# Loading indexed weights with register-addressed DMAs instead of gathers through DRAM

## The diff under test

The gathers, the two DRAM arrays and the loads from them are gone. The indices are loaded as one row, engines load them into registers, and each batch row's 32x32 weight is one DMA of 4 KB from the table onto the diagonal. For block 0 SyncE issues the DMAs of groups 0 and 1 and ScalarE those of groups 2 and 3; for block 1 SyncE issues those of three groups and GpSimd those of the last; for the later blocks SyncE issues all. Block 0 is conditioned group by group. The loads of the second part of the up weights, the experts and the down weights change their places, the down weights land in the part of `x_sb` that belongs to the last two blocks, the splits of the up and down weights stand at other places of block 0, the first two up chunks of block 0 are interleaved, and 16 products on the constant tile are left of 26.

```diff
-WARM = 26
+WARM = 16
+SPLIT_DOWN_AT = [(0, 5), (0, 6), (0, 7), (1, 0)]
+LOWER = TILES // 2
...
-        down_raw = result_flat.rearrange("p (c t) -> p c t", c=CH)
...
-        first_dram = nc.dram_tensor("w_first_by_batch", [TILES * Q, C * D], f32, kind="Internal").ap()
-        all_dram = nc.dram_tensor("w_by_batch", [ROWS_B, C * D], f32, kind="Internal").ap()
...
+        down_raw = x_sb[:, GROUPS - CH:GROUPS, :]
...
+        def conditions(engine, group, count):
+            _, values = nc.values_load_multi_w_load_instructions(
+                cond_row[0:1, Q * group:Q * (group + count)], [engine],
+                skip_runtime_bounds_check_because="a condition is an index into the table by the kernel's contract")
+            return values
+
+        def weights_of(row):
+            return cond_w[bass.ds(row, 1), :, :].rearrange("s c d -> (s c) d")
...
         def _(sp):
-            sp.dma_start(cond_col[:, :], cond.rearrange("(b o) -> b o", o=1)).then_inc(cond_landed, 16)
+            sp.dma_start(cond_row[:, :], cond.rearrange("(o b) -> o b", o=1)).then_inc(cond_row_landed, 16)
             sp.dma_start(x_sb[:, groups(0), :], x_rows[:, groups(0), :]).then_inc(x_landed[0], 16)
             sp.dma_start(up_raw[:, :, up_cols(0)], up_rows[:, :, up_cols(0)]).then_inc(up_landed[0], 16)
-
-            sp.wait_ge(first_gathered, 16)
-            sp.dma_start(first_dram, w_first).then_inc(first_written, 16)
-            sp.dma_start(up_raw[:, :, up_cols(1)], up_rows[:, :, up_cols(1)]).then_inc(up_landed[1], 16)
+            sp.wait_ge(cond_row_landed, 16)
+            values = conditions(mybir.EngineType.SP, 0, LOWER)
             sp.wait_ge(wd_zeroed[0], 1)
-            sp.wait_ge(first_written, 16)
-            for q in range(Q):
-                sp.dma_start(wd[C * q:C * q + C, groups(0), D * q:D * q + D], first_by_q[q]) \
-                    .then_inc(wd_landed[0], 16)
+            for n in range(LOWER * Q):
+                g, q = n // Q, n % Q
+                sp.dma_start(wd[C * q:C * q + C, g, D * q:D * q + D], weights_of(values[n])) \
+                    .then_inc(wd_first_landed[g], 16)
             sp.dma_start(eg_raw[:, :, 0:T], expert_w.rearrange("(k p) h -> p k h", p=P)).then_inc(eg_landed, 16)
             sp.dma_start(eg_raw[:, :, T:EG], gate_w.rearrange("(k p) e -> p k e", p=P)).then_inc(eg_landed, 16)
-
-            sp.wait_ge(all_gathered, 16)
-            sp.dma_start(all_dram, w_all).then_inc(all_written, 16)
+            sp.dma_start(up_raw[:, :, up_cols(1)], up_rows[:, :, up_cols(1)]).then_inc(up_landed[1], 16)
+
             sp.dma_start(x_sb[:, groups(1), :], x_rows[:, groups(1), :]).then_inc(x_landed[1], 16)
+            values = conditions(mybir.EngineType.SP, TILES, TILES - 1)
             sp.wait_ge(wd_zeroed[1], 1)
-            sp.wait_ge(all_written, 16)
...
+            for n in range(TILES * Q - Q):
+                g, q = TILES + n // Q, n % Q
+                sp.dma_start(wd[C * q:C * q + C, g, D * q:D * q + D], weights_of(values[n])) \
+                    .then_inc(wd_second_landed[0], 16)
             sp.dma_start(down_raw[:, :, :], down_w.rearrange("(c p) h -> p c h", p=P)).then_inc(down_landed, 16)
...
+            def fetch(j):
+                if TILES * (j + 1) > GROUPS - CH:
+
+                    sp.wait_ge(down_lo_ready, DOWN_PARTS)
                 sp.dma_start(x_sb[:, groups(j), :], x_rows[:, groups(j), :]).then_inc(x_landed[j], 16)
...
+                values = conditions(mybir.EngineType.SP, TILES * j, TILES)
+                for n in range(TILES * Q):
+                    g, q = TILES * j + n // Q, n % Q
+                    sp.dma_start(wd[C * q:C * q + C, g, D * q:D * q + D], weights_of(values[n])) \
+                        .then_inc(wd_landed[j], 16)
...
+            for j in range(2, BLOCKS - 2):
+                fetch(j)
+            store(0)
+            for j in range(BLOCKS - 2, BLOCKS):
+                fetch(j)
+            for j in range(1, BLOCKS - 1):
+                store(j)
...
         def _(pe):
...
+            def conditioning_first():
+                pe.wait_ge(x_landed[0], 16)
+                for g in (0, LOWER):
+                    pe.wait_ge(wd_first_landed[g], 16 * Q)
+                    condition(0, 0, g)
+                    condition(0, 1, g)
+                pe.wait_ge(wd_first_landed[1], 16 * Q)
+                condition(0, 0, 1)
+                pe.wait_ge(wd_first_landed[LOWER + 1], 16 * Q)
+                condition(0, 0, LOWER + 1).then_inc(hid_done, 1)
+                condition(0, 1, 1)
+                condition(0, 1, LOWER + 1).then_inc(hid_done, 1)
...
+            def up(j, c):
+
+                if j == 0 and c == 0:
+                    up_rounded(j, 0)
+                    up_rounded(j, 1)
+                    up_rest(j, 0)
+                elif j == 0 and c == 1:
+                    up_rest(j, 1)
+                else:
+                    up_rounded(j, c)
+                    up_rest(j, c)
...
         def _(act):
...
+            act.wait_ge(consts_ready, 1)
+            act.activation(table_loaded[:, :], minus_half[:, :], ACT.Copy)
+            act.wait_ge(cond_row_landed, 16)
+            values = conditions(mybir.EngineType.Activation, LOWER, LOWER)
+            act.wait_ge(wd_zeroed[0], 1)
+            for n in range(LOWER * Q):
+                g, q = LOWER + n // Q, n % Q
+                act.dma_start(wd[C * q:C * q + C, g, D * q:D * q + D], weights_of(values[n])) \
+                    .then_inc(wd_first_landed[g], 16)
             split_up(0)
-            split_up(1)
+            hidden(0, 0)
+            hidden(0, 1)
             act.wait_ge(eg_landed, 32)
             act.activation(eg_hi[:, :, :], eg_raw[:, :, :], ACT.Copy).then_inc(eg_hi_ready, 1)
-            hidden(0, 0)
-            hidden(0, 1)
...
+                    if j == 0 and c == 1:
+                        split_up(1)
                     rectify(j, c)
-                    if j == 0 and c >= CH - DOWN_PARTS:
-                        split_down(c - (CH - DOWN_PARTS))
+                    if (j, c) in SPLIT_DOWN_AT:
+                        split_down(SPLIT_DOWN_AT.index((j, c)))
...
         def _(pool):
...
-            pool.indirect_dma_start(
-                out=w_first, out_offset=None, in_=table,
-                in_offset=bass.IndirectOffsetOnAxis(ap=cond_col[0:TILES * Q, 0:1], axis=0)) \
-                .then_inc(first_gathered, 16)
-            pool.indirect_dma_start(
-                out=w_all, out_offset=None, in_=table,
-                in_offset=bass.IndirectOffsetOnAxis(ap=cond_col[:, 0:1], axis=0)).then_inc(all_gathered, 16)
             pool.memset(wd[:, TILES:GROUPS, :], 0.0).then_inc(wd_zeroed[1], 1)
+            pool.wait_ge(cond_row_landed, 16)
+            last = 2 * TILES - 1
+            values = conditions(mybir.EngineType.Pool, last, 1)
+
+            pool.wait_ge(wd_first_landed[0], 16 * Q)
+            pool.wait_ge(wd_zeroed[1], 1)
+            for q in range(Q):
+                pool.dma_start(wd[C * q:C * q + C, last, D * q:D * q + D], weights_of(values[q])) \
+                    .then_inc(wd_second_landed[1], 16)
```

More of the change, by code:

```diff
@@ L33, in adaln_ffn @@
     up_rows = up_w.rearrange("(k p) i -> p k i", p=P)
-    table = cond_w.rearrange("s c d -> s (c d)")
     ctx = ExitStack()
@@ L59, in adaln_ffn @@
         wd = sb("wd", [P, GROUPS, P])
-        cond_col = sb("cond_col", [P, 1], i32)
+        cond_row = sb("cond_row", [1, ROWS_B], i32)
+        table_loaded = sb("table_loaded", [P, 1])
         warm = sb("warm", [P, 512], bf16)
@@ L84, in adaln_ffn @@
         up_raw = result_flat.rearrange("p (k i) -> p k i", k=K)
-        down_raw = result_flat.rearrange("p (c t) -> p c t", c=CH)
-        moe_flat = moe[:, :, :, :].rearrange("p a b t -> p (a b t)")
-        w_first = moe_flat[0:TILES * Q, 0:C * D]
-        w_all = moe_flat[:, C * D:2 * C * D]
-        first_dram = nc.dram_tensor("w_first_by_batch", [TILES * Q, C * D], f32, kind="Internal").ap()
-        all_dram = nc.dram_tensor("w_by_batch", [ROWS_B, C * D], f32, kind="Internal").ap()
-        first_by_q = first_dram.rearrange("(g q) (c d) -> q c g d", q=Q, c=C)
-        all_by_q = all_dram.rearrange("(g q) (c d) -> q c g d", q=Q, c=C)
+        down_raw = x_sb[:, GROUPS - CH:GROUPS, :]
         up_ps = [bank(f"up_ps{n}") for n in range(UPB)]
@@ L102, in adaln_ffn @@
         up_landed = [sem(f"up_landed{n}") for n in range(UP_PARTS)]
[L103 to L107, removed]
+        down_landed, eg_landed, ln_landed = map(sem, ("down_landed", "eg_landed", "ln_landed"))
+        cond_row_landed = sem("cond_row_landed")
+        wd_first_landed = [sem(f"wd_landed_group{g}") for g in range(TILES)]
+        wd_second_landed = [sem("wd_second_landed_sp"), sem("wd_second_landed_pool")]
+        wd_landed = {j: sem(f"wd_landed_block{j}") for j in range(2, BLOCKS)}
         result_moved = [sem("result_moved_even"), sem("result_moved_odd")]
@@ L184, in _ @@
```

(66 more changed lines are left out.)

## The computation

```python
w = weights[conditions]                               # (128, 32, 32)
hidden = jnp.einsum('bct,bcd->bdt', x, w)             # x: (128, 32, 256)
logits = jnp.einsum('bsh,he->bse', hidden, gate_w)
routing_weights, _ = jax.lax.top_k(logits, 2)
h = jnp.square(jax.nn.relu(jnp.einsum('bsh,hi->bsi', hidden, up_w)))
y = jnp.einsum('bsi,ih->bsh', h, down_w) \
    + jnp.einsum('bsh,hd->bsd', hidden, expert_weight) * routing_weights.sum(-1, keepdims=True)
mu = y.mean(-1, keepdims=True)
var = jnp.mean(jnp.square(y - mu), -1, keepdims=True)
return x + (y - mu) * jax.lax.rsqrt(var + 1e-5) * ln_gamma + ln_beta
```

## The kernel as it stood

| | before |
|---|---|
| median of three runs | 237.86 us (237.44 to 238.45) |
| the profiled execution, its time and its span | 238.47 us, 236.5 us |
| mean granted clock of TensorE over the span | 0.985 |
| TensorE matmul busy (PE) | 225.8 us, 96% |
| TensorE weight load busy (PEld) | 193.3 us, 82% |
| VectorE busy (DVE) | 147.2 us, 62% |
| GpSimd busy (POOL) | 132.3 us, 56% |
| ScalarE busy (ACT) | 107.2 us, 45% |
| moved by DMA | 15,713 packets, 12.95 MB |

### One profiled run, no edit

The page is one execution under the profiler, slowest core; times in us unless marked ns, Lnnn a source line. Parts: engine busy times, 40 slices in busy tenths (PEclk is TensorE's granted clock), DMA queues, the critical chain, the costliest instruction groups (busy, mean ns, idle before and its releaser), DMA issues.

```text
span 236.5 us, 3575 instructions
## 1 busy us (share of the span) xinstructions
PE 225.8 (96%) x1250; PEld 193.3 (82%) x1250; DVE 147.2 (62%) x376; ACT 107.2 (45%) x184; POOL 132.3 (56%) x120
## 2 busy tenths in 40 slices
PE   7489999999999999999999999999999999999991
PEld 3178887888888888888888888888888988888991
DVE  1254696656667666566666666567666566666785
ACT  2247984554455444544444444544443544444200
POOL 4404877465644675365645675455754665566522
PEclk9959999999999999999999999999999999999999
DMA  5679991000110002000020002000020002000021
GB/s 189 199 231 229 204 346 48 4 1 0 48 43 0 1 0 91 1 0 0 13 79 0 3 0 89 1 3 0 1 89 3 0 0 89 4 0 0 35 79 67
DMA packets 15713, 12.95 MB, mean 55 GB/s; under 512 B 5168, under 2 KB 14896, under 8 KB 15696
## 3 DMA queue, kind: packets, MB, share of 16 engines
q1 hardware_dynamic: 15520, 12.14, 17.2%
q0 software_dynamic: 176, 0.59, 0.8%
HBM read 7.94 MB, written 4.78 MB: 54 GB/s over the span
## 4 chain that ended last, share of the span: by engine, by line
PE 86%; DMA 4%; DVE 3%; POOL 2%; issue 2%; ACT 1%; SPq 1%; POOLq 0%; DVEq 0%
PE up_ps L230 35%; PE down_ps L268 24%; PE down_ps L270 12%; PE hid_ps L217 5%; PE moe_ps L286 3%; PE moe_ps L284 3%; PE moe_ps L285 3%; DMA moe<-in_L_cond_weights_dram,cond_col 1%; POOL sq_lo L471 1%; DMA w_first_by_batch<-moe 1%; DVE down_hl L429 1%; DMA cond_col<-in_itok_B_dram 1%; DMA wd<-w_first_by_batch 1%; PE moe_ps L217 1%; POOL x_sb L480 1%
## 5 line engine op out<-in xcount | busy, mean ns | idle before, releaser
L471 POOL TENSOR_TENSOR sq_lo<-square,sq_hi 128x512 fp32r<-128x512 f32 x64 | 83.7, 1308 | 71.1 <-DVE square L369 70.8
L268 PE MATMUL down_ps<-down_hl,sq_hi 128*128 128x512 f32 x248 | 88.8, 393 | 0.3 <-POOL sq_lo L471 0.3
L270 PE MATMUL down_ps<-down_hl,sq_lo 128*128 128x256 f32 x248 | 69.6, 280 | 0.0
L369 DVE SCALAR_TENSOR_TENSOR square<-up_ps,relu 128x512 f32<-128x512 f32 x64 | 44.0, 687 | 38.3 <-ACT relu L323 38.3
L268 PEld LDWEIGHTS down_ps<-down_hl,sq_hi 128*128 128x128 f32 x248 | 46.5, 188 | 11.3 <-issue 0.7
L323 ACT ACTIVATE relu<-up_ps 128x512 f32<-128x512 f32 x64 | 38.2, 597 | 35.0 <-PE up_ps L230 34.7
L230 PE MATMUL up_ps<-hid_hi,up_hi 128*128 128x512 f32 x128 | 52.5, 410 | 0.0
L230 PE MATMUL up_ps<-hid_hi,up_lo 128*128 128x512 f32 x128 | 50.6, 395 | 0.0
L270 PEld LDWEIGHTS down_ps<-down_hl,sq_lo 128*128 128x128 f32 x248 | 46.7, 188 | 2.3
L325 ACT ACTIVATE sq_hi<-relu 128x512 fp32r<-128x512 f32 x64 | 40.5, 633 | 2.0
L230 PE MATMUL up_ps<-hid_lo,up_hi 128*128 128x512 f32 x128 | 40.0, 394 | 0.0
(11 more groups left out here) (44 smaller groups left out, 207.2 us busy)
## 6 DMA issues: line engine op xcount, KB each, us to landing
x_sb<-in_x_dram SPq DMA_DIRECT2D x8, 512.0 KB, 6.4
out_dram<-result SPq DMA_DIRECT2D x7, 512.0 KB, 2.9
result<-in_L_ffn_up_w_dram SPq DMA_DIRECT2D x2, 512.0 KB, 4.6
result<-in_L_ffn_down_w_dram SPq DMA_DIRECT2D x1, 1024.0 KB, 5.7
w_by_batch<-moe SPq DMA_DIRECT2D x1, 512.0 KB, 3.7
out_dram<-result SPq DMA_DIRECT2D x4, 128.0 KB, 1.7
wd<-w_by_batch SPq DMA_DIRECT2D x4, 96.0 KB, 5.9
eg_raw<-L_ffn_expert_weight_dram SPq DMA_DIRECT2D x1, 256.0 KB, 2.5
```

The costliest lines, as they stand in the source:

```text
L268: pe.matmul(dst[:, :], a_hi, down_hl[:, c, :, :].rearrange("p s t -> p (s t)"), start=(c == 0), stop=False)
L270: mm = pe.matmul(dst[:, T:2 * T], a_lo, down_hl[:, c, 0, :], start=False, stop=(c == CH - 1))
L369: dve.scalar_tensor_tensor(square[:, c % 2, :], up_ps[c % UPB][:, :], 0.0, relu[:, c % 2, :], ALU.max, ALU.mult).then_inc(square_done, 1)
L471: pool.tensor_tensor(sq_lo[:, j % 2, c, :], square[:, c % 2, :], sq_hi[:, j % 2, c, :].bitcast(f32), ALU.subtract).then_inc(sq_lo_done, 1)
```

## Measured

The kernel now needs 1.8% less time.

| | before | after |
|---|---|---|
| median | 237.95 us (four runs) | 233.9 us (233.87 to 233.94, four runs) |
| ratio to the kernel before | | 0.9822 (95% interval 0.9801 to 0.9843) |
| span of the profiled execution | 236.5 us | 232.2 us |
| mean granted clock | 0.985 | 0.998 |
| packets and bytes by DMA | 15,713, 12.95 MB | 17,015, 11.81 MB |

The kernel became 1.8% faster, 4.2 us by the ratio, against the 3.0 us that were forecast.

The account below looks back on a forecast made before the run. TensorE is busy 96%, so the time is set by how early its first up product starts and whether weights keep up. Starting 3.5 us earlier, less 0.5 us given back: 237.9 - 3.0 = 234.9 us, range 232.8 to 238.2 us.

Parts of the forecast that it names:

- The main cause: Start of block 0: gather and store leave the chain of transfers ahead of the first up product, about 6.0 us.
- The price of an issue: Block 0's weight loads: eight issues on each of two queues take about 3.5 us, plus 1 to 2 us register work.
- Its rival, an issue of 1 us: Issue through a register takes about 1 us, not 0.44; block 0 arrives about 13 us, time about 240.5 us; slower 0.14.
- The start: Block 0: last group arrives at about 10 us, first up product near 12.5 us, 3.5 us earlier.
- The clock: TensorE before the change: clock 0.50, the 1.2 GHz level, from 12 to 16 us after idling; no gain given for it.
- What comes back: Block 0: later up weights, their split between the ReLUs and down weights behind twelve more small loads cost 0.5 us.
- the issues of the later blocks: Blocks after block 0: their weight DMA issues, some 8 us a block, fit beside TensorE's unchanged work.

## Afterwards

### Why the prediction was right, and where it fell short

The prediction said 234.9 us (232.8 to 238.2 us); the time is 233.9 us. By the ratio to the kernel before, 0.9822, the gain is 4.2 us, where 3.0 us were forecast. Ratios below are to the kernel before as well.

**The main cause was named: the weights of block 0 arrive earlier.** They reach the diagonal without the gather (3.48 us) and the store to DRAM (2.50 us). They had all landed at 9.4 us instead of 12.4 us, and the first up product started at 10.94 us instead of 15.97 us. With block 0 gathered again in the changed kernel, and 26 constant products, the time was that of the kernel before (ratio 0.9999). With block 0 gathered again and 42 constant products, which kept TensorE busy and its clock up, the ratio was 0.9985 against the changed kernel's 0.9822: 3.9 us for the earlier arrival. The traces say 3.7 us, up to 0.5 us of it due to the constant products themselves, which outlasted the landing.

**The price of an issue was right.** The prediction put eight issues at 3.5 us with 1 to 2 us more for register work; the trace shows 3.87 us for eight, register work between them included, and 0.73 us ahead of them. Its rival, an issue of 1 us, did not come: one takes 0.5 us. Two engines issued eight each at the same time, in 3.74 and 3.87 us. The Trainium skill, "DMA: Bandwidth & Descriptors", section "Issuing engines are not separate DMA queues", says that starting DMAs from several engines saves only the time on the sequencers; here it was that time that stood on the chain.

**The start was mis-sized by 1.5 us.** The prediction had the last group at about 10 us and the first up product near 12.5 us, 3.5 us earlier; it was 5.03 us earlier. The last group landed at 9.4 us: the registers were loaded from 2.31 us on instead of 2.75 us and the last issue was out at 7.1 instead of 7.5 to 8.5 us, while the landing took 2.62 instead of 2.0 us. From the last landing to the first up product the prediction allowed 2.5 us, and 1.5 us were needed. The kernel before needed 3.5 us there, for all four groups at the 1.2 GHz level; the changed kernel has two groups left, at the 2.4 GHz level. So a part of this term is the clock's: with block 0 gathered, 42 constant products in place of 26 brought the first up product from 15.27 to 14.67 us, 0.6 us.

**The clock was seen and left out of the sum.** Before, the granted clock was 0.50 from 12 to 16 us, after 3.98 us of idling; in the changed kernel TensorE idles at most 0.63 us at a time and the clock stays at 1.00. The lead grew from 5.03 to 6.00 us over the first twelve up products. How much of the final gain is the clock's stays open. With only 6 constant products in the changed kernel, so that TensorE idled 3.41 us, the first down product came 1.55 us later and the time was 0.8 us longer by the ratios, with overlapping intervals. With block 0 gathered, 42 products in place of 26 brought the first down product 1.13 us forward in the traces, but the ratio only from 0.9999 to 0.9985, 0.3 us, again with overlapping intervals.

**What comes back was mis-sized.** 0.5 us was forecast and 1.74 us came back. TensorE waits for the low half of the second part of the up weights (0.4 us, by the starts of the products 0.5 us) and for the scaling of the expert product (0.3 us, by the starts 0.5 us), and it stands 0.6 us ahead of the second half of the first down product, where it stood 0.31 us before. The rest is spread.

**That the total came near is in part luck.** By the trace the lead is 1.26 us larger than forecast: 1.53 us more at the start, 0.97 us more from the clock behind it, 1.24 us less for what came back. The missing clock and the missing waits nearly cancelled.

**A step was missing.** The prediction took the lead at the first up product, less 0.5 us, for the gain at the end. The kernel before had a second limit close behind the first: beta and gamma were issued behind four 96 KB loads of the later blocks' weights, and GpSimd's work on the squares of block 0 stands behind their landing. The timeline of the kernel before, and below it gamma's time from issue to landing, show how close:

```profile
22.88 0.53 SPq L189 DMA_DIRECT2D beta_b<-in_L_ffn_ln_beta_dram  x1
23.45 0.43 SPq L191 DMA_DIRECT2D gamma_b<-in_L_ffn_ln_gamma_dram  x1
...
28.31 1.75 POOL L480 TENSOR_TENSOR x_sb<-x_sb,beta_b 128x512 f32<-128x512 f32 x1
```

```profile
DMA to landing us min/median/max: 4.2/4.2/4.2
```

Gamma had landed at 27.6 us, and GpSimd came to this instruction at 28.31 us straight from its work and did not wait. The margin was 0.7 us; a start of block 0 that is earlier by more makes it wait. With register-addressed DMAs for block 0 alone and the later blocks gathered as before, the first up product came at 11.75 us and the kernel was still slower than before (ratio 1.0044): gamma landed at 30.0 us, 2.4 us later than before, GpSimd stood 5.27 us and TensorE 4.2 us. In the changed kernel beta and gamma are issued at 16.77 and 17.38 us, ahead of the weights of blocks 2 to 7, since those are no longer loaded in one piece, and GpSimd does not wait for them. So the gain needs both parts: without the early weights of block 0 the ratio is 0.9999, without the new loads of the later blocks 1.0044, with both 0.9822. The prediction said that the issues of the later blocks, some 8 us a block, fit beside TensorE's work. They did (16 issues took 8.93 us), but these loads were a condition of the gain and not a matter of no account.

Not tried: register-addressed DMAs for block 0 alone with beta and gamma moved ahead of the 96 KB loads, which would show whether the second part is only their place in the queue. In the kernel before with 42 constant products this move took the ratio from 1.002 to 0.9957. Not tried either: the new places of the splits and the interleaved first up chunks by themselves.

### What to carry to other kernels

When a start gets earlier, list the next thing that every engine waits for in the stage behind it, and compare its landing time with the new need, not with the old one; a wait of 0 in the old trace may hide a margin of 0.7 us, as here. An indexed fetch of a few rows that stood on the critical path was cheaper here as small DMAs with addresses from registers than as gather, store and reload: 16 issues of 0.5 us each on two queues at once and 2.62 us of landing, against 8 us for the three transfers, and the last weight landed 3.0 us earlier. Put small loads that an in-order engine needs ahead of large strided ones in the same queue; here that was worth 0.6% of the time, once the start was earlier.

### What the runs showed of the hardware

- Loads of 96 KB in pieces of 128 bytes can hold the queue that issues them. In the kernel before with 42 constant products four took 5.05 us to issue: the first two 0.58 and 0.53 us, the third 2.47 us. The changed kernel's 4 KB loads took 0.5 us each. What the third waited for is not shown.
- The granted clock is not a full record of TensorE's speed. In the changed kernel with 6 constant products, up products started 0.43 us apart after 3.41 us of idling and 0.25 us apart a moment later, and the record says 1.00 for all of 8 to 14 us. The Trainium skill, "TensorE: Matmul & The Clock Gate", section "Seeing it yourself", warns that the clock's trace events have been seen to be unreliable; the durations here agree with the warning.
- A busy TensorE alone (42 constant products) was worth nothing in the kernel before (ratio 1.002). Together with beta and gamma moved up it was worth 0.4% (ratio 0.9957).
